# Transposing x by half tiles, one filter head at a time, ahead of an f32 Toeplitz convolution

**Trace summary.** The page is one execution under the profiler, slowest core; times in us unless marked ns, Lnnn a source line. Parts: engine busy times, 40 slices in busy tenths (PEclk is TensorE's granted clock), DMA queues, the critical chain, the costliest instruction groups (busy, mean ns, idle before and its releaser), DMA issues.

```text
span 1337.1 us, 19647 instructions
## 1 busy us (share of the span) xinstructions
PE 1258.1 (94%) x6581; PEld 676.7 (51%) x6676; DVE 923.4 (69%) x1536; ACT 407.5 (30%) x601; POOL 343.7 (26%) x288
## 2 busy tenths in 40 slices
PE   2399999998987999999999999999999999999997
PEld 0377777766663444444444444444444444444443
DVE  7679888887865666665666665666665666655665
ACT  2244544535441322222222222222222322222222
POOL 3333443434430221112221122221121221121210
PEclk9899999999997999999999999999999999999999
DMA  3289999988853223322233322233322233322222
GB/s 98 73 233 288 287 280 293 290 277 273 262 164 116 47 69 73 86 69 61 69 73 77 82 64 64 68 72 76 84 61 67 68 70 77 83 61 69 69 61 77
DMA packets 137593, 161.51 MB, mean 121 GB/s; under 512 B 101644, under 2 KB 101854, under 8 KB 136286
## 3 DMA queue, kind: packets, MB, share of 16 engines
q1 hardware_dynamic: 137566, 161.16, 44.3%
HBM read 113.28 MB, written 25.49 MB: 104 GB/s over the span
## 4 chain that ended last, share of the span: by engine, by line
PE 68%; issue 0%; DVE 0%; ACT 0%
PE ps_o L1088 23%; PE ps_g L1063 23%; PE ps_u L1063 22%; PE ps_t L1073 0%; ACT h_t L1191 0%; DVE ps_o L1143 0%; DVE res L1146 0%
## 5 line engine op out<-in xcount | busy, mean ns | idle before, releaser
L1217 POOL TENSOR_TENSOR h_int<-h,rounder 128x512 bf16<-128x512 f32 x186 | 186.9, 1027 | 698.6 <-ACT h L1182 688.9
L1063 PE MATMUL ps_g<-wgu,rows 128*128 128x512 bf16 (+1 forms) x1516 | 327.1, 358 | 5.9 <-PEq L413 4.9
L1063 PE MATMUL ps_u<-wgu,rows 128*128 128x512 bf16 (+1 forms) x1493 | 324.9, 357 | 2.3
L1088 PE MATMUL ps_o<-wd,h_t 128*128 128x512 bf16 (+1 forms) x1376 | 317.1, 380 | 1.8 <-issue 0.2
L1114 DVE SCALAR_TENSOR_TENSOR g_buf<-ps_g,sx_all,wide 128x512 f32<-128x512 f32 x192 | 132.3, 689 | 242.3 <-PE ps_g L1063 242.3
L1176 ACT ACTIVATE g_buf<-g_buf 128x512 f32<-128x512 f32 x192 | 112.5, 586 | 596.8 <-DVE g_buf L1114 596.8
L851 PE MATMUL ps_y<-u,toep 128*128 128x512 f32 (+7 forms) x1024 | 265.5, 413 | 2.2 <-ACT s_rows L720 0.9
L1063 PEld LDWEIGHTS ps_g<-wgu,rows 128*128 128x128 bf16 x1536 | 145.1, 98 | 163.5 <-issue 13.2
L1088 PEld LDWEIGHTS ps_o<-wd,h_t 128*128 128x128 bf16 (+1 forms) x1408 | 134.3, 98 | 177.9 <-issue 34.4
L1063 PEld LDWEIGHTS ps_u<-wgu,rows 128*128 128x128 bf16 x1536 | 147.2, 98 | 152.0 <-issue 1.7
L851 PEld LDWEIGHTS ps_y<-u,toep 128*128 128x128 f32 x1024 | 177.3, 192 | 89.3 <-issue 57.1
(11 more groups left out here) (139 smaller groups left out, 608.9 us busy)
## 6 DMA issues: line engine op xcount, KB each, us to landing
toep<-k_rev SPq DMA_DIRECT2D x64, 512.0 KB, 5.8
res<-in_x SPq DMA_DIRECT2D x64, 256.0 KB, 3.8
out_x<-res SPq DMA_DIRECT2D x64, 256.0 KB, 3.2
wide<-in_L_ffn_w_gate SPq DMA_DIRECT2D x22, 512.0 KB, 6.6
wide<-in_L_ffn_w_up SPq DMA_DIRECT2D x22, 512.0 KB, 8.6
wide<-in_L_ffn_w_down SPq DMA_DIRECT2D x8, 1376.0 KB, 8.3
rows<-in_x SPq DMA_DIRECT2D x32, 256.0 KB, 6.8
x_more<-in_x SPq DMA_DIRECT2D x32, 256.0 KB, 6.8
```

The costliest lines, as they stand in the source:

```text
L1063: last = pe.matmul(bank[:, 0:n], xq[:, par, c, :], wgu[:, NC - 1 - c, first + cols.start:first + cols.stop], start=(c == 0), stop=(c == NC ...
L1088: last = pe.matmul(ps_o[o][:], h_t[0:width, c, :], wd[0:width, c, o * W:(o + 1) * W], start=(c == 0), stop=(c == FC - 1))
L1217: pool.tensor_tensor(h_int[:, piece(j)], h[:, par, piece(j)], rounder[:].to_broadcast([P, n]), ALU.subtract).then_inc(h_int_ready, 1)
```

**Starting point.**

| what | value |
|---|---|
| median of 3 runs | 1340.17 us (1339.75 to 1340.23) |
| the profiled execution | 1339.75 us, its span 1337.1 us |
| granted TensorE clock, mean | 0.990 |
| PE busy, whole span | 1258.1 us (94%) |
| DVE, ACT, POOL busy | 923.4, 407.5, 343.7 us |
| 100 to 200 us: PE busy, DVE busy, DMA share | 99.91 us, 90.04 us, 0.99 |
| 300 to 340 us: PE busy, DVE busy, DMA share | 36.57 us, 32.08 us, 0.86 |
| 340 to 420 us: PE busy, DVE busy, DMA share | 63.90 us, 52.52 us, 0.65 |

**Reference program.**

```python
# x: (B=64, H=64, L=1024) f32; F = 2752
K = 2.0 * jnp.einsum('hn,hnl->hl', Ct, jnp.exp(P)).real      # a filter of length L per head h
y = irfft(rfft(x, n=2 * L) * rfft(K, n=2 * L))[..., :L]      # causal convolution along L, head by head
y = (y + x * D[:, None]) * mask                              # mask: position < length of the batch row
s = max(abs(t)) / 127                                        # fake_quant, by row, of y, of h and of all weights
gate, up = q(y) @ q(w_gate).T, q(y) @ q(w_up).T              # 1024 -> 2752
out = x + q(silu(gate) * up) @ q(w_down).T                   # 2752 -> 1024
```

**Modification.** Before, x of a tile is turned in two groups of four transposes: each takes all 128 rows (both heads) of one block of 128 positions, and group k holds half of the positions. Both groups stand behind the convolution of head 0 of the tile before. Now a group holds one head: eight transposes of 64 rows by 128 positions, with a 64 x 64 piece of the identity. Group hh stands behind the convolution of head hh, and each of the two convolutions waits only for its own half of u. u has one buffer for each head instead of two for each tile, and its copy has no strides. On TensorE turn_max and spread_inv now come right behind the convolution, ahead of the transposes of x and of the weights. On ScalarE the copy of the second half moves behind the copies of the weights.

```diff
-        u = sb("u", [P, 2, 2, NC, B])
+        u = sb("u", [P, 2, NC * B])
...
-            def take_u(i, par, k):
-                half = slice(k * NC // 2, (k + 1) * NC // 2)
-                act.wait_ge(x_turned, 2 * i + k + 1)
-                if not isinstance(i, int) or i >= 2:
-                    act.wait_ge(conv_done, 2 * i - 2)
-                act.activation(u[:, par, :, half, :], ps_x[k][:].rearrange("p (c h b) -> p h c b", h=2, b=B),
-                               ACT.Copy).then_inc(u_done, 1)
+            def take_u(i, hh):
+                act.wait_ge(x_turned, 2 * i + hh + 1)
+                if not isinstance(i, int) or i >= 1:
+                    act.wait_ge(conv_done, 2 * i + hh - 1)
+                act.activation(u[:, hh, :], ps_x[hh][:], ACT.Copy).then_inc(u_done, 1)
...
                 if has(i, TILES - 1):
-                    take_u(i + 1, 1 - par, 0)
-                    take_u(i + 1, 1 - par, 1)
+                    take_u(i + 1, 0)
...
                 if gate_stage(i):
                     place_w(i, par, 0)
+                if has(i, TILES - 1):
+                    take_u(i + 1, 1)
                 if gate_stage(i):
...
-            def turn_x(par, k):
-                for c in range(NC // 2):
-                    first = (k * NC // 2 + c) * P
-                    last = pe.transpose(ps_x[k][:, c * P:(c + 1) * P], x_bufs[par][:, first:first + P], ident[:])
+            def turn_x(i, par, hh):
+                rows = slice(hh * B, (hh + 1) * B)
+                for c in range(NC):
+                    last = pe.transpose(ps_x[hh][:, c * B:(c + 1) * B], x_bufs[par][rows, c * P:(c + 1) * P], ident[rows, rows])
                 last.then_inc(x_turned, 1)
...
-                pe.wait_ge(u_done, 2 * i + 2)
+                pe.wait_ge(u_done, 2 * i + hh + 1)
...
                 for hh in range(2):
                     convolve(i, par, hh)
-                    if not last_one and hh == 0:
+                    if not last_one:
                         await_x(i + 1, 1 - par)
-                        for k in range(2):
-                            turn_x(1 - par, k)
-                    if gate_stage(i) or down_stage(i):
-                        turn_w(i, par, hh if gate_stage(i) else 2 * hh)
-                        if hh == 0 and not gate_stage(i):
-                            turn_w(i, par, 1)
                     if not isinstance(i, int) or i >= 1:
                         if hh == 0:
                             turn_max(i - 1)
                         else:
                             spread_inv(i - 1)
+                    if not last_one:
+                        turn_x(i + 1, 1 - par, hh)
+                    if gate_stage(i) or down_stage(i):
+                        turn_w(i, par, hh if gate_stage(i) else 2 * hh)
+                        if hh == 0 and not gate_stage(i):
+                            turn_w(i, par, 1)
```

More of the change, by code:

```diff
@@ L686, in place_w @@
                 last.then_inc(w_placed, 1)
-            for k in range(2):
-                take_u(0, 0, k)
+            for hh in range(2):
+                take_u(0, hh)
             round_gu(0, 0, 0)
@@ L846, in convolve @@
                 out = ps_y[hh][:].rearrange("p c b -> p (c b)")
-                ahead = u[:, par, hh].rearrange("p c b -> p (c b)")
                 for dist in range(NC):
@@ L850, in convolve @@
                     n = (NC - dist) * B
-                    last = pe.matmul(out[:, dist * B:NC * B], toep[:, slot, block_cols], ahead[:, 0:n],
+                    last = pe.matmul(out[:, dist * B:NC * B], toep[:, slot, block_cols], u[:, hh, 0:n],
                                      start=(dist == 0), stop=(dist == NC - 1), skip_group_check=True)
@@ L886, in _ @@
             await_x(0, 0)
-            for k in range(2):
-                turn_x(0, k)
+            for hh in range(2):
+                turn_x(0, 0, hh)
             def body(i, par):
```

**Estimate beforehand.** The prediction took TensorE to bound the tile loop while gate and up weights are packed, with recoverable waits where w_down is packed. It summed 1340.2 + 3 - 8 = 1335 us, range 1328 to 1357.

**After the run.** Run time went up by 0.93%.

| | before | after |
|---|---|---|
| median | 1340.05 us (4 runs) | 1352.47 us (4 runs, 1351.18 to 1354.37) |
| ratio | | 1.0093 [1.008, 1.0107] |
| span of the profiled execution | 1337.1 us | 1351.2 us |
| a gate tile in the steady run, by its convolutions | 10.06 us | 10.77 us |
| from the start of tile 22 to that of tile 31 (w_down's eight tiles and the one ahead of them) | 107.34 us | 107.87 us |

The kernel is slower by 12.4 us. The two traces differ by 14.1 us, and 14.0 of them are there when the feed-forward begins, so nearly all of it arises in the tile loop. The granted clock is full in both from 80 to 280 us. At the first convolution of tile 1 the kernel after is 0.19 us behind, at tile 22 it is 13.88 us behind, at tile 31 14.41 us. The gate tiles lose it and the w_down tiles give nothing back.

What follows compares the result with a forecast made beforehand.

Steps and rivals of the forecast that it cites:

- That TensorE sets the pace of the gate tiles: Tile loop before about 400 us: TensorE busy 99.91 of 100 us, so removing a copy or wait gains nothing there.
- 16 transposes at 0.06 us, +0.1 us a tile: Turning x on TensorE: 16 half-size transposes take 0.96 us, adding 0.1 us a tile, 3 us over 32 tiles.
- The wait where w_down is packed goes, -8 us: w_down tiles: spread_inv first and x transposes filling TensorE's wait for ACT's copy leave little of 8.7 us waits; -8 us.
- turn_max has about 0.2 us of slack: TensorE's order: turn_max, though moved ahead, keeps about 0.2 us slack through the half moved behind the other convolution.
- The named way to the other side: Each transpose paced by its 0.11 us f32 weight load: +0.87 us a tile, about 1360 us; slower overall given 0.32.

**Why the prediction was wrong.**

The forecast was a faster kernel, 1335 us; it is 1352.5 us, 0.93% slower. The measured time lies inside the stated range, but on the other side of the time before. Two terms made up the sum, and both were mis-sized: the cost was 0.71 us a gate tile and not 0.1, and the gain came to nothing.

**That TensorE sets the pace of the gate tiles: right.** It has no gap in them after, and two waits of under 0.3 us before, and the loss shows in them: 13.7 us of the 14.0 us that the traces differ by at the feed-forward come between tile 1 and tile 22.

**"16 transposes at 0.06 us, +0.1 us a tile": the step that failed.** The gate tile grew by 0.71 us. The pace was right: 64-row transposes of one head follow each other at 0.06 us, and the weight loads keep up. What was missing is a price for each visit to 64-row operands, a run of them between pieces of 128 rows. In two visits the 16 took 1.29 us, against 0.89 for the eight of full height and 0.94 in one visit, where the two heads also overlapped a little. A kernel that cut each visit in two, with the same number of transposes, took 11.33 us a gate tile instead of 10.77, with TensorE never idle: 0.28 us for each visit more. By the lengths of four and eight transposes (0.39 and 0.64 us), 0.14 us of a visit depend on nothing inside it, and the 128-row piece ahead of it lasts 0.05 to 0.09 us longer. The eight of full height have no fixed part. This is the main cause of the measured outcome: two visits a tile at 0.22 to 0.23 us make about 0.45 of the 0.71 us that a gate tile gained, 9 to 10 us of the whole. The rest is 0.1 us for the 16 small transposes themselves (16 x 0.0625 against 0.89) and 0.14 us for the new order, 0.10 of it at the two convolutions, which now follow a weight turn directly. That last part is there with full-height transposes in the new order too, where a gate tile without its wait takes 10.20 us.

The Trainium skill, "TensorEngine Tiling (Array Packing)", section "Key Properties", says that a change of tiling mode drains TensorE, while different tiles can load and multiply at the same time. The runs agree with both: 0.22 us or more for going to 64 rows and back, and 16 transposes with the two heads in turn in 0.65 us, the time of eight of one head. That it is a drain is the page's word; the runs show the price, and that it goes by the visit.

**"The wait where w_down is packed goes, -8 us": the wait went, the time did not.** TensorE's waits for ScalarE's copy (8.7 us in all) and VectorE's for the scale are both gone. But from tile 22 to tile 31, where w_down is packed, the kernel took 107.87 us, against 107.34. Two things took the place of the waits. One is the first term again: 0.71 us more TensorE work in each of nine tiles would be 6.4 us (an estimate), where the sum had 0.1 a tile. The other is a new wait. The quantisation starts earlier, and so its rounding step meets GpSimd's three instructions at another point: it takes up to 2.40 us instead of 0.98, and y_max comes late for turn_max, the step that turns it on TensorE, which had been moved ahead of everything else: 2.9 us in five tiles. With the rounding exchanged for a step that reads PSUM (the rounding of y left out), that step took 1.22 us, the later w_down tiles, of 12.1 to 12.5 us, took 11.4, and the stretch took 103.54 us, 4.3 less than the kernel as changed and 3.8 less than the kernel before. So some 4 us of the 8 were there to be had, and GpSimd's hold ate them. The kernel before was not run with that step, so what it alone would give there is open.

The Trainium skill, "SBUF — State Buffer", section "Who interferes with whom", says that VectorE and GpSimd share a pair of SBUF ports, which a tensor_scalar in a 2-port mode must have for its whole length, while a VectorE instruction with at most one SBUF input and no such mode does not contend with GpSimd. The trace agrees: 0.69 us free and 2.3 to 2.4 us when begun at the start of a GpSimd instruction for the tensor_scalar that rounds, 1.21 to 1.22 us at all times for the two steps that have one input in PSUM.

**"turn_max has about 0.2 us of slack": true in the gate tiles of the kernel as changed, wrong in five w_down tiles, where it waits 0.5 to 0.6 us.** In the gate tiles it was a near thing. With turn_max and spread_inv moved alone and x turned as before, the kernel took 1371.8 us: the rounding took 2.3 us in nearly every gate tile, TensorE waited 1.4 us a tile for y_max, and with the PSUM-reading step in its place a gate tile fell from 11.78 to 10.73 us. In the kernel as changed GpSimd's two instructions of a gate tile stand apart, and the rounding falls between them (0.69 us). Where both halves were turned in one visit and copied back to back, as x was before, the rounding was held again (mostly 2.1 us, and 2.4 with the heads in turn). So turning the halves in two places and copying the second later keeps them apart (the two were not tried one by one); the split costs TensorE time and also pays for the new order.

**The named way to the other side, each transpose paced by a 0.11 us weight load:** it fell. They go at 0.06 us. The kernel came out slower for another reason than the one named.

**What to carry to other kernels.**

Price 64-row transposes on a full TensorE not by their number alone but by the visits, the runs of them between 128-row work: here a visit costs 0.22 to 0.28 us beyond its transposes, so put them together, and put the two halves of the rows in turn where they fill different banks (that is shown for the transposes themselves, not by a faster kernel). When a change starts a VectorE step earlier, look at what GpSimd does at that new time: here the rounding, which reads and writes SBUF only, took 2.3 us instead of 0.69 when it began with a GpSimd instruction of 1.9 us. A step that waits for another engine goes first in an in-order queue only if its input is there for certain, since all behind it waits as well.

**What the runs showed of the hardware that was not expected.**

- A run of 64-row f32 transposes costs 0.14 us beyond 0.0625 us for each, and the 128-row matmuls ahead of it last 0.05 to 0.09 us longer; eight transposes of 128 rows cost 0.11 us each and nothing beyond.
- Transposes of rows 0 to 63 and of rows 64 to 127 run side by side when they alternate: 16 in 0.65 us, against 0.94 us with one head after the other and 0.89 us for eight of 128 rows that do the same work.
- With only the order on TensorE changed, the rounding step, 0.69 us when free, took 2.2 to 2.3 us in nearly every gate tile, as it now began together with a GpSimd instruction of 1.9 us. That made a gate tile 1.6 us longer.
